# Attention value products of a decoder: one sequence after the other, or both alternating

## Chip, cores and metric

The kernel runs on one NeuronCore of a Trainium2 chip. The metric is the device time of one execution in microseconds (us), lower is better. TensorE (PE in the profile, PEld for its weight loads) multiplies, VectorE (DVE), ScalarE (ACT) and GpSimd (POOL) do the element-wise work, SyncE (SP) issues the transfers.

## What is computed

A decoder layer over x of 32 sequences, 64 tokens, 128 features: a convolution block, then causal cross attention with 16 heads of 64, then a mixture of 32 experts, each followed by a layer norm. Only the attention is touched:

```python
q = (x @ Wq + bq).reshape(b, tq, H, DQ)
kv = ctx @ Wkv + bkv                      # k and v, H heads of 64 each
scores = jnp.einsum('bqhd,bkhd->bhqk', q, k) / jnp.sqrt(64.)
scores = jnp.where(causal, scores, -inf)
attn = jax.nn.softmax(scores, axis=-1)
out = jnp.einsum('bhqk,bkhd->bqhd', attn, v).reshape(b, tq, H * DV)   # the value products
return out @ Wo + bo
```

All operands of the scores and of the value products are float32.

## The kernel before

A tile is two sequences (2 x 64 tokens on 128 partitions); there are 16 tiles (NT). Each engine has a hand-written program; they meet only through semaphores, and each engine works strictly in its own order. Attention is a software pipeline: `att_steps` calls `step` for n = 0 to 18, and step n works on tile n (`t`), n-1 (`t1`), n-2 (`t2`) and n-3 (`t3`). Even steps do the projections for two tiles at once, so the pattern repeats every two steps.

TensorE's order in one step is: in even steps eight blocks k = 0 to 7 of key and query projections (through the helper `split`, lines 1074 to 1076, three matmuls each for two column blocks); the values of `t1` (again 1074 to 1076, moving 512 columns); the output projection of `t3` (line 1297, 16 matmuls); eight transposes of the attention weights of `t2` (line 1305); in some steps four transposes of expert weights (line 1319); the scores of `t` (line 1338); the value products of `t2` (line 1348); one transpose of the normed `t3` (line 1355). A projection block k writes PSUM bank k % 4, so it waits until ScalarE (keys, line 637) or VectorE (queries, line 977) has emptied that bank two blocks earlier.

The path of a tile through the other engines after its scores: VectorE masks the two halves (line 1050) and takes the row maximum (1052); GpSimd subtracts it (509); ScalarE takes the exponential (653); VectorE sums and inverts (991 to 995) in the next step; GpSimd scales (499); TensorE transposes (1305); ScalarE copies the transposed weights to SBUF (662); TensorE makes the value products (1348) into PSUM banks 4 and 5; ScalarE copies each bank to SBUF (670); TensorE projects (1297) in the step after. Then VectorE adds the residual and takes statistics (1008 to 1012), GpSimd makes the inverse deviation (492, 494), VectorE norms (1001), TensorE transposes (1355), ScalarE copies twice (674, 675). In steps 8 to 15 VectorE also runs the expert routing (lines 829 to 895) in pieces between these. In steps 16 to 18 (the drain) the first units of the expert layer are mixed in.

A value product has 64 keys and 64 features, so it uses a quarter of TensorE's array: the partitions of its keys choose the upper or lower rows (first or second sequence, `b`), the partitions of its output the left or right columns (even or odd head). The trace has two weight loads and two matmuls for each float32 product, so a tile has 64 of each. In the kernel before, the 16 heads of the first sequence come first (upper rows, left and right columns in turn, all into bank 4), then those of the second (lower rows, bank 5). The semaphore `pe_o` rises after each sequence, and ScalarE's first copy waits for the first rise.

Of the kernel before, what the change touches and what calls it, by code (L numbers as in the profile page):

```python
# [16 lines left out]
B, S, D = 32, 64, 128  # L17
NT = B * S // P
H, DK = 16, 64
# [65 lines left out]
def decoder(nc, const_cols, consts, x, ctx, mask, lam_re, lam_im, c_re, c_im, skip_d, ln_g, ln_b,  # L85
            wq, bq, wkv, bkv, wo, bo, gate_w, e_bias, up_w, down_w, sh_up, sh_down, out):
    with ExitStack() as stack:
        def sb(name, shape, dt=F32):
            return stack.enter_context(nc.sbuf_tensor(name, shape, dt))
# [12 lines left out]
        def con(name, rows=P):  # L102
            a, n = const_cols[name]
            return cst[0:rows, a:a + n]
# [4 lines left out]
        def bank(n, k=1):  # L109
            return psum[:, n:n + k, :].rearrange("p a b -> p (a b)")  # L110
# [17 lines left out]
        at = [att_b[:, s * H * S:(s + 1) * H * S].rearrange("p (h q) -> p h q", h=H) for s in range(2)]  # L128
# [14 lines left out]
        v_sl = [sb(f"v{s}", [P, H, DK]) for s in range(2)]  # L143
# [85 lines left out]
        def sems(names):  # L229
            return [stack.enter_context(nc.semaphore(n)) for n in names.split()]  # L230
# [8 lines left out]
        pool_sub, act_exp, dve_sum, dve_guard, dve_rinv, pool_norm, pe_o, act_ot = sems("pool_sub act_exp dve_sum dve_guard dve_rinv pool_norm pe_o act_ot")  # L239
# [829 lines left out]
        def _(pe):  # L1069
            mm, tr = nc.tensor.matmul, nc.tensor.transpose  # L1070

            def split(out, w, v):

                mm(out, w[0], v[0], start=True, stop=False)  # L1074
                mm(out, w[1], v[0], start=False, stop=False)  # L1075
                return mm(out, w[0], v[1], start=False, stop=True)  # L1076
# [55 lines left out]
            for i, name in enumerate(("ker_a", "ker_b")):  # L1132
                last = mm(bank(1)[:, i * P:(i + 1) * P], con(name, S), kern_gamma, start=True, stop=True)
# [100 lines left out]
            def step(q, s):  # L1234
                t, t1, t2, t3, t4 = (Tile(q, s, lag) for lag in range(LAGS + 2))
# [15 lines left out]
                if t.live:  # L1251
                    if s % 2 == 0:

                        for k in range(HP):
# [15 lines left out]
                            for i in range(2):  # L1270
# [3 lines left out]
                                last = split(bank(k % 4)[:, i * 2 * P:(i + 1) * 2 * P], [part[:, block] for part in w], [part[:, tokens] for part in v])  # L1274
# [12 lines left out]
                if t3.live:  # L1287
# [8 lines left out]
                    for c in range(HP):  # L1296
                        last = mm(res, ot[t3.two][:, c, :], wo_sb[:, c, :], start=c == 0, stop=c == HP - 1)  # L1297
                    last.then_inc(pe_wo, 1)
                if t2.live:
# [4 lines left out]
                    for c in range(HP):  # L1304
                        last = tr(bank(4, 2)[:, c * P:(c + 1) * P], sm[t2.slot][:, c, :, :].rearrange("p b k -> p (b k)"), ident)  # L1305
# [19 lines left out]
                if t.live:  # L1325
# [3 lines left out]
                    for b in range(2):  # L1329
# [6 lines left out]
                        for h in range(H):  # L1336
                            rows = slice(h % 2 * DK, (h % 2 + 1) * DK)
                            last = mm(bank(2 + b)[(h % 2) * S:(h % 2 + 1) * S, (h // 2) * S:(h // 2 + 1) * S], qt[rows, h // 2, tokens], kt[rows, h // 2, tokens], start=True, stop=True)  # L1338
                        last.then_inc(pe_s, 1)
                if t2.live:  # L1340

                    if not t.live:
                        pe.wait_ge(act_at, t2.n(1, 1))
                        pe.wait_ge(dve_v, t2.n(2, 2))
                    for b in range(2):
                        keys = slice(b * S, (b + 1) * S)
                        for h in range(H):
                            last = mm(bank(4 + b)[(h % 2) * DK:(h % 2 + 1) * DK, (h // 2) * S:(h // 2 + 1) * S], v_sl[t2.two][keys, h, :], at[t2.two][keys, h, :], start=True, stop=True)  # L1348
                        last.then_inc(pe_o, 1)
                if t3.live:  # L1350

                    pe.wait_ge(dve_x2, t3.n(1, 1))
# [8 lines left out]
                if n >= NT:  # L1361
                    units_of(unit, n, 1)

            att_steps(step)

            ffn_steps(unit, tail)
# [22 lines left out]
```

## Time and profile before

| | |
|---|---|
| median of 3 runs | 401.85 us (401.30 to 402.36) |
| the profiled execution | 401.35 us, its span 399.6 us |
| PE / PEld busy | 345.0 / 275.6 us of the span |
| DVE / ACT / POOL busy | 299.3 / 207.1 / 224.9 us |
| value products, 16 tiles | lines 1348: 1024 weight loads and 1024 matmuls |
| mean granted TensorE clock | 0.968 of full speed |

The span is what the profiler saw from the first to the last instruction; 1.75 us of the execution lie around it. Busy times are unions: two matmuls in the array at one time count once. Ends of matmuls are modelled by the profiler, starts are recorded.

### The profile page before, as it was taken

The page shows a single profiled execution, that of the slowest core. Times are in us where ns is not written, and L with a number is a line of the kernel's source. Part 1 is how long each engine was busy: PE and PEld are TensorE (multiplying, and loading weights), DVE is VectorE, ACT ScalarE, POOL GpSimd, SP SyncE. Part 2 cuts the span into 40 slices and gives each one's busy share as a digit, 9 for nine tenths or more (in the row PEclk, how much of TensorE's full clock was granted, in tenths as well). Part 3 has the DMA queues.
Part 4 walks back from the last instruction along what each step waited for, and adds up shares of the span by engine and source line. Part 5 has one row for each costly group of instructions (what it writes and reads, how often), then busy time and mean ns, then how long its engine had stood idle before and what let it go on. Part 6 is the DMA issues. An engine that isn't in the chain of part 4 may idle for free.

```text
span 399.6 us, 9114 instructions
## 1 busy us (share of the span) xinstructions
PE 345.0 (86%) x3621; PEld 275.6 (69%) x3621; DVE 299.3 (75%) x646; ACT 207.1 (52%) x390; POOL 224.9 (56%) x247
## 2 busy tenths in 40 slices
PE   0498888999999898997989959998779879999991
PEld 0225577999999798896988958676446456777760
DVE  3978795776666878878788774774998968888951
ACT  3344273444645265243452547665466666786661
POOL 0457374545647166262542636595547657897891
PEclk9999998999999999999999989999698989999997
DMA  3980040000000000000000000000000000010010
GB/s 77 352 217 15 0 121 2 15 2 17 2 2 16 0 16 2 2 3 0 4 2 2 2 2 2 2 0 0 3 0 0 1 28 1 0 28 0 0 30 27
DMA packets 11853, 9.92 MB, mean 25 GB/s; under 512 B 1401, under 2 KB 10402, under 8 KB 11810
## 3 DMA queue, kind: packets, MB, share of 16 engines
q1 hardware_dynamic: 11810, 9.33, 8.2%
q8 instruction: 29, 0.48, 0.5%
q14 instruction: 14, 0.11, 0.1%
HBM read 8.28 MB, written 1.05 MB: 23 GB/s over the span
## 4 chain that ended last, share of the span: by engine, by line
PE 55%; DVE 23%; POOL 7%; ACT 7%; issue 5%; DMA 1%; SPq 1%; DVEq 0%; ACTq 0%; POOLq 0%
PE psum L1074 7%; PE psum L1075 6%; PE psum L1076 6%; PE psum L1338 6%; PE psum L1297 5%; PE psum L1348 3%; PE psum L1187 3%; PE psum L1188 3%; PE psum L1189 3%; DVE cst L991 3%; PE psum L1305 3%; PE psum L1211 2%; POOL att_a L509 2%; PE psum L1093 2%; DVE cst L1052 2%
## 5 line engine op out<-in xcount | busy, mean ns | idle before, releaser
L467 POOL TENSOR_TENSOR parts<-nat,parts 128x512 fp32r<-128x512 f32 x48 | 62.3, 1308 | 18.9 <-ACT parts L629 15.0
L1074 PE MATMUL psum<-parts 128*128 128x256 f32 (+1 forms) x160 | 53.0, 331 | 11.2 <-DVE att_d L977 7.2
L607 ACT ACTIVATE att_d<-psum 128x512 f32<-128x512 f32 x63 | 37.7, 599 | 28.8 <-PE psum L1076 28.0
L1075 PE MATMUL psum<-parts 128*128 128x256 f32 (+1 forms) x160 | 49.8, 311 | 0.0
L1076 PE MATMUL psum<-parts 128*128 128x256 f32 (+1 forms) x160 | 49.8, 311 | 0.0
L935 DVE TENSOR_TENSOR att_d<-psum,att_d 128x512 f32<-128x512 f32 x55 | 37.9, 689 | 15.1 <-ACT att_d L607 14.9
L492 POOL TENSOR_TENSOR lnst<-lnst,eps 128x1 f32<-128x1 f32 x16 | 3.0, 190 | 73.9 <-DVE lnst L1012 73.9
L1187 PE MATMUL psum<-parts 128*128 128x512 f32 x72 | 40.1, 557 | 4.4 <-DVE att_d L911 2.8
L1074 PEld LDWEIGHTS psum<-parts 128*128 128x128 f32 x160 | 31.6, 198 | 16.5 <-DVE att_d L977 10.2
L509 POOL TENSOR_TENSOR att_a<-att_a,cst 128x1024 f32<-128x1024 f32 x16 | 30.5, 1909 | 21.1 <-DVE cst L1052 21.1
L662 ACT ACTIVATE att_b<-psum 128x1024 f32<-128x1024 f32 x16 | 16.4, 1025 | 47.6 <-PE psum L1305 47.6
L467 POOL TENSOR_TENSOR parts<-att_b,parts 128x512 fp32r<-128x512 f32 x24 | 30.9, 1292 | 12.1 <-ACT parts L629 12.1
L1074 PE MATMUL psum<-x2t_hi,parts 128*128 128x512 f32 x72 | 31.9, 443 | 5.9 <-DVE nat L927 3.2
L1338 PE MATMUL psum<-att_d 64*64 64x64 f32 x1024 | 34.9, 220 | 1.3 <-DVE att_d L977 0.9
L1338 PEld LDWEIGHTS psum<-att_d 64*64 64x64 f32 x1024 | 31.8, 135 | 5.0 <-issue 4.3
L670 ACT ACTIVATE att_c<-psum 128x512 f32<-128x512 f32 x32 | 19.1, 599 | 27.6 <-PE psum L1348 27.6
L499 POOL TENSOR_TENSOR att_a<-att_a,cst 128x1024 f32<-128x1024 f32 x16 | 30.4, 1902 | 3.7 <-DVE cst L995 3.7
L1297 PEld LDWEIGHTS psum<-wo_sb,att_c 128*128 128x128 f32 x256 | 31.3, 193 | 1.5 <-issue 0.3
L1076 PEld LDWEIGHTS psum<-parts 128*128 128x128 f32 x160 | 31.2, 195 | 1.6
L629 ACT ACTIVATE parts<-nat 128x512 fp32r<-128x512 f32 x48 | 29.9, 623 | 4.6 <-DVE nat L927 2.7
L1075 PEld LDWEIGHTS psum<-parts 128*128 128x128 f32 x160 | 31.4, 196 | 0.6
L1297 PE MATMUL psum<-wo_sb,att_c 128*128 128x128 f32 x256 | 31.4, 276 | 0.0
(236 smaller groups left out, 869.8 us busy)
## 6 DMA issues: line engine op xcount, KB each, us to landing
x_sb<-x SPq DMA_DIRECT2D x4, 256.0 KB, 5.7
ctx<-ctx SPq DMA_DIRECT2D x16, 64.0 KB, 1.9
out<-att_d SPq DMA_DIRECT2D x4, 256.0 KB, 2.5
att_a<-L_xattn_Wq SPq DMA_DIRECT2D x1, 512.0 KB
att_a<-L_xattn_Wkv SPq DMA_DIRECT2D x1, 512.0 KB
att_c<-L_xattn_Wkv SPq DMA_DIRECT2D x1, 512.0 KB, 6.6
bv_b<-L_xattn_bkv SPq DMA_DIRECT2D x1, 512.0 KB, 7.3
wo_sb<-L_xattn_Wo SPq DMA_DIRECT2D x1, 512.0 KB, 9.1
```

Of the source, the lines that this page charges most:

```text
L467: tt(in_lo[c % 3], inner_sl[c % IN_SLOTS], f32(in_hi[c % IN_SLOTS]), ALU.subtract).then_inc(pool_inlo, 1)
L499: tt(m, m, over(st[:, 3, :], [P, H, S], 2), ALU.mult).then_inc(pool_norm, 1)
L509: tt(m, m, over(st[:, 0, :], [P, H, S], 2), ALU.subtract).then_inc(pool_sub, 1)
L607: activation(relu_sl[c % 3], bank(h_bank(g, c)), ACT.Relu).then_inc(act_relu, 1)
L629: activation(in_hi[c % IN_SLOTS], inner_sl[c % IN_SLOTS], ACT.Copy).then_inc(act_inhi, 1)
L935: tt(prod_sl[c % 3], bank(share_bank(g, c)), relu_sl[c % 3], ALU.mult).then_inc(dve_prod, 1)
L1074: mm(out, w[0], v[0], start=True, stop=False)
L1075: mm(out, w[1], v[0], start=False, stop=False)
L1076: return mm(out, w[0], v[1], start=False, stop=True)
L1187: mm(bank(DOWN), weight(NC + c, 1, 0), in_hi[c % IN_SLOTS], start=c == 0, stop=False)
L1297: last = mm(res, ot[t3.two][:, c, :], wo_sb[:, c, :], start=c == 0, stop=c == HP - 1)
L1338: last = mm(bank(2 + b)[(h % 2) * S:(h % 2 + 1) * S, (h // 2) * S:(h // 2 + 1) * S], qt[rows, h // 2, tokens], kt[rows, h // 2, tokens], s ...
```

## The change

The 32 value products of a tile are issued in one loop in which the two sequences alternate. Four neighbours are: upper rows and left columns, lower rows and right columns, lower rows and left columns, upper rows and right columns, that is, the four quarters of the array, and then the next two heads. The products, their operands and their places in PSUM are the same. The two rises of `pe_o` by one are replaced by one rise by two at the end, so ScalarE's copies of both banks wait for the last product.

```diff
-                    for b in range(2):
+                    for i in range(2 * H):
+                        b, h = (i + i // 2) % 2, i // 4 * 2 + i % 2
                         keys = slice(b * S, (b + 1) * S)
-                        for h in range(H):
-                            last = mm(bank(4 + b)[(h % 2) * DK:(h % 2 + 1) * DK, (h // 2) * S:(h // 2 + 1) * S], v_sl[t2.two][keys, h, :], at[t2.two][keys, h, :], start=True, stop=True)
-                        last.then_inc(pe_o, 1)
+                        last = mm(bank(4 + b)[(h % 2) * DK:(h % 2 + 1) * DK, (h // 2) * S:(h // 2 + 1) * S], v_sl[t2.two][keys, h, :], at[t2.two][keys, h, :], start=True, stop=True)
+                    last.then_inc(pe_o, 2)
```

## Rows read from the trace of the kernel before

**Rows 1.** The page: span, busy time and share of each engine.
```profile
span 399.6 us, 9114 instructions
PE 345.0 (86%) x3621; PEld 275.6 (69%) x3621; DVE 299.3 (75%) x646; ACT 207.1 (52%) x390; POOL 224.9 (56%) x247
```

**Rows 2.** The page: shares of the chain that ended last, by line.
```profile
PE psum L1074 7%; PE psum L1075 6%; PE psum L1076 6%; PE psum L1338 6%; PE psum L1297 5%; PE psum L1348 3%; PE psum L1187 3%; PE psum L1188 3%; PE psum L1189 3%; DVE cst L991 3%; PE psum L1305 3%; PE psum L1211 2%; POOL att_a L509 2%; PE psum L1093 2%; DVE cst L1052 2%
```

**Rows 3.** Value products, grouped by line and form: busy us, mean ns, idle before.
```profile
L1348 PE MATMUL psum<-att_b,v 64*64 64x64 f32 x1024 | 31.4, 220 | 0.0
```

**Rows 4.** The chain in order of time: start, length, what; one tile's scores.
```profile
43.47 2.08 PE psum L1338 x64
```

**Rows 5.** Timeline (start, length, engine, line): value products of two tiles, an output projection.
```profile
70.41 1.86 PE L1348 MATMUL psum<-att_b,v 64*64 64x64 f32 x63
...
197.69 1.95 PE L1297 MATMUL psum<-wo_sb,att_c 128*128 128x128 f32 x16
...
241.38 1.91 PE L1348 MATMUL psum<-att_b,v 64*64 64x64 f32 x64
```

**Rows 6.** Timeline of two steps, from an even step's scores to its successor's projections.
```profile
70.63 0.69 DVE L1050 TENSOR_TENSOR att_a<-psum,maskb 128x512 f32<-128x512 f32 x1 [0.49 <-PE psum L1338]
72.65 1.91 POOL L509 TENSOR_TENSOR att_a<-att_a,cst 128x1024 f32<-128x1024 f32 x1 [6.64 <-DVE cst L1052]
75.68 1.22 DVE L991 TENSOR_REDUCE cst<-att_a 128x16 f32<-128x1024 f32 x1 [0.27 <-ACT att_a L653]
79.12 0.41 DVE L1001 TENSOR_SCALAR cst<-psum,lnst 128x128 f32<-128x128 f32 x1 [0.94 <-POOL lnst L494]
82.06 1.91 POOL L509 TENSOR_TENSOR att_a<-att_a,cst 128x1024 f32<-128x1024 f32 x1 [1.11 <-DVE cst L1052]
84.96 1.07 ACT L637 ACTIVATE att_d<-psum 128x512 f32<-128x512 f32 x2
85.64 0.35 PE L1074 MATMUL psum<-parts 128*128 128x256 f32 x1
```

**Rows 7.** Timeline, PE: projection matmuls that had waited, their idle time and releaser.
```profile
62.82 0.39 PE L1074 MATMUL psum<-parts 128*128 128x256 f32 x1 [1.38 <-ACT att_d L637]
...
132.63 0.38 PE L1074 MATMUL psum<-parts 128*128 128x256 f32 x1 [0.81 <-DVE att_d L977]
...
182.89 0.38 PE L1074 MATMUL psum<-parts 128*128 128x256 f32 x1 [1.05 <-ACT att_d L637]
209.46 0.39 PE L1074 MATMUL psum<-parts 128*128 128x256 f32 x1 [1.13 <-DVE att_d L977]
```

**Rows 8.** PE's waits from 117 to 217 us: total, times, longest.
```profile
PE psum L1074 <- DVE att_d L977: 6.6, 8, 1.2
```

**Rows 9.** Stretches: length, busy of PE, PEld, DVE, ACT, POOL, granted clock, DMA.
```profile
60.00:63.40 3.40, 1.56 (x10) 1.36 (x11) 2.09 (x3) 2.03 (x3) 2.42 (x2) 1.00 0.00 0
63.40:66.80 3.40, 3.40 (x14) 3.03 (x13) 1.98 (x6) 0.60 (x1) 1.91 (x1) 0.50 0.00 0
206.70:210.10 3.40, 2.27 (x19) 2.07 (x18) 3.26 (x10) 2.03 (x3) 1.33 (x2) 1.00 0.00 0
210.10:213.50 3.40, 2.57 (x19) 2.10 (x18) 3.30 (x8) 0.60 (x1) 0.00 (x0) 1.00 0.00 0
```

**Rows 10.** Timeline of the drain's first value products and what follows.
```profile
242.23 0.60 ACT L593 ACTIVATE parts<-psum 128x512 fp32r<-128x512 f32 x1
242.71 1.23 ACT L670 ACTIVATE att_c<-psum 128x512 f32<-128x512 f32 x2
243.39 0.60 PE L1319 MATMUL psum<-cst,nat 128*128 128x128 f32 x4
243.99 0.28 ACT L675 ACTIVATE x2t_hi<-psum 128x128 fp32r<-128x128 f32 x1
244.53 0.75 PEld L1297 LDWEIGHTS psum<-wo_sb,att_c 128*128 128x128 f32 x5
```

**Rows 11.** The chain in order of time behind the drain's second value products.
```profile
250.20 1.05 ACT att_c L670 x2
```

## Prediction

> **What bounds the kernel now.** I read first the page's busy times: TensorE has 345.0 us of work in a span of 399.6 us, more than any other engine, and weight loads 275.6 us [rows 1]. A change that takes matmul time away looks promising by that number. Then the shares of the chain that ended last: the value products, line 1348, hold 3% of it [rows 2], 12.0 us of 399.6, although they keep TensorE busy for 31.4 us [rows 3]. So at most some six of sixteen blocks lie on the chain at all. The third view is the timeline of the steps where the chain names TensorE without a break, 62.8 to 116.8 us, and there the reader is to see that TensorE is tied with a second path. Follow a tile from its scores [rows 6]: VectorE masks the second half at 70.63 as soon as the scores end and takes the maximum; GpSimd starts at 72.65 on that maximum; the exponential ends just before VectorE's sum at 75.68, which waited for it (0.27 us); residual and statistics follow directly; VectorE's norm at 79.12 waited 0.94 us for GpSimd's inverse deviation; masks and maximum of the next tile follow directly; GpSimd starts at 82.06 on that maximum; the exponential follows it; ScalarE's key copy at 84.96, a pair of 1.07 us, sits behind the exponential in its queue, so the first of the pair ends near 84.96 + 1.07 / 2 = 85.50. TensorE's block k = 6, which needs that copy, starts at 85.64. Nothing stands between these links, and none is a value product. TensorE arrives, after two blocks of value products, at the very time at which the other path is ready.
>
> The fourth view is the waits of TensorE. From 117 to 217 us, where routing fills VectorE, it waits eight times for queries, 6.6 us in all [rows 8]; the longest 1.2; single ones are 0.81 and 1.13 us, and one for keys is 1.05 us [rows 7]. In 206.70 to 210.10 us VectorE is busy for 3.26 of 3.40 us, TensorE for 2.27 [rows 9]. In these steps TensorE is early already.
>
> **The change, part by part.**
>
> *Order of the products.* Sixteen blocks of 64 matmuls. One full-array matmul of the same type with twice the columns takes (1.95 - 0.28) / 15 = 0.111 us from start to start (0.28 being about the length of the last) [rows 5]; half of that, 0.056 us, is what one with 64 columns would take alone. The scores, which use two diagonal quarters throughout, do 64 in 2.08 us [rows 4], less the 0.22 us of the last one [rows 3]: 1.86 / 64 = 0.029 us each. So two quarters work at once now. Do four? The value products of the drain, alone in the array, need 1.91 us [rows 5], 0.17 us less than the scores. The only difference in use of the array is that they pass from the upper to the lower rows in the middle, where lower quarters can begin while upper ones finish. That gain of about 6 x 0.029 us shows work in more than two quarters. Bounds: at two quarters the block stays at 1.91 - 0.22 = 1.69 us of starts; at four it takes 64 x 0.029 / 2 = 0.93 us. I take the lower bound, because the middle of the block already shows the overlap: 0.76 us less per block, 12.2 us of TensorE work.
>
> Here a rule of the Trainium skill speaks against the change. "TensorE: Matmul & The Clock Gate", section "Wait — 56ns, not 53.3ns?", says that matmul starts never follow closer than about 25 ns, however few the columns. By it a block would need 64 x 25 ns = 1.6 us, an estimate from that page, and nearly nothing would be saved. The whole drain block averages 1.69 / 64 = 26.4 ns [rows 5], which agrees with the page only until one sees that its two halves run at 29 ns and its middle faster.
>
> *Where 0.76 us per block goes.* In the tied steps TensorE reaches block k = 6 after two shorter blocks, 1.5 us earlier, and waits there for the key copy at 84.96: gain zero, because that copy depends on the scores two steps back and on nothing that TensorE now does sooner. The cover is VectorE's and GpSimd's path; if it were 1.5 us shorter, the gain would be 1.5 us per two steps. In the four routed pairs the waits of [rows 7] grow instead by 1.2 to 1.5 us (the smaller where the transpose of line 1355 finds the norm not yet there): gain zero again.
>
> In the drain no such path stands beside the first block, 241.38 us. TensorE's transposes at 243.39 could begin 0.76 us earlier, but they need ScalarE's copy that started at 242.23 and took 0.60, so 242.88 us with the hand-over: 0.5 us gained. The output projection, loads at 244.53, needs the copy at 243.99, which stands behind the two output copies [rows 10]. These two take 1.23 us now, the second waiting for TensorE; behind one another they take 1.05 [rows 11]. So that copy comes 0.18 us earlier and ends at 244.09; the projection starts at about 244.13, **0.4 us** early. At the second drain block ScalarE already does both copies in 1.05 us after other work [rows 11], so it adds nothing.
>
> *The single rise.* ScalarE's first copy loses its head start of half a block. Cost: the pair ends 1.05 us after the products in place of about 0.6, 0.45 later; but the products end 0.76 sooner, so the pair still ends 0.3 us sooner. That cover is the shorter block; if the block keeps its length, the delay shows in the drain, 0.45 us. Behind the wait on ScalarE stand the copies of the normed tile, which the next output projection waits for; TensorE has the values' six matmuls in between.
>
> *Longer waits and the clock.* At 60.00 to 63.40 us TensorE was busy 1.56 of 3.40 us, with a wait of 1.38 us in it; the granted clock was 1.00 there and 0.50 in the next 3.40 us, that is, it fell from 2.4 to 1.2 GHz [rows 7, 9]. At 206.70 to 210.10, with 2.27 us busy, it was 1.00 and stayed so in the next 3.40 us [rows 9]. The four routed waits (0.81, 1.2, 1.05, 1.13 us) become 2.0 to 2.6 us; a stretch like the last one keeps about 2.27 - 1.3 = 1.0 us of work, less than before the fall seen. Price of a fall: 3.4 us at half clock lose 1.7 us of work; of that the next wait swallows (6.6 - 0.81 - 1.20 - 1.13) / 5 = 0.69 us, the mean of the other five [rows 7, 8]. Net 1.0 us. Bounds: no fall, 0; a fall at all four, 4.0. Where a fall lands within a wait isn't fixed by the kernel, so I take a third of four, 1.3 us.
>
> **Sum.** 401.35 (profiled execution) - 0.4 + 1.3 = 402.25, say 402.2 us. The median of the runs is 0.5 us above that execution, inside the 1.2 us (0.3%) that a measurement of this kernel can tell from no change.
>
> **Rivals.**
> - *The clock holds.* The waits only grow. 401.35 - 0.4 = 400.9 us. For it: a wait of 1.13 us did not lower the clock [rows 7, 9]. Against: they more than double. 0.20.
> - *The clock falls in three or four routed pairs:* the other side. Place: blocks k = 4 to 7 of steps 8, 10, 12 and 14. It decides from the third fall: 400.9 + 3.0 = 403.9, four give 404.9. 0.16.
> - *The saving comes through.* The chain's 12.0 us are 12.0 / 1.86 = 6.4 blocks, each giving 0.76: 401.35 - 4.9 = 396.5 us. Against: the second path of [rows 6] has no slack to give. For: the chain's own naming. 0.12.
> - *Starts have a limit of their own* near 26 ns, or the quarters do not overlap further: the blocks stay, the late copy costs 0.45 in the drain: 401.8 us. 0.12. The page's rule above is this case.
>
> **Chances.** The forecast, one or two falls, 401.9 or 402.9 us, has 0.40; one fall is no change, two lie on the edge. Faster: most of the third rival and a little of the first, 0.15. Slower: the second rival and a third of the forecast, 0.28. No change: 0.57. The range from 400.3 to 404.2 us leaves out the third rival and the four falls, together under 0.2.
>
> **What would show it.** Right: line 1348 takes about 1.1 us per tile in the timeline, its busy sum falls from 31.4 to about 19 us; TensorE's waits at line 1074 for lines 637 and 977 grow by about 10 us in all; steps of the attention keep their period (scores at 70.6 and 93.6 us); stretches at a granted clock of 0.50 appear between 130 and 216 us. Wrong: waits that do not grow while the scores move forward, which means that I have read a tie where VectorE had room; or a block that stays near 1.9 us.

## The result, and the profile after

The changed kernel took 399.70 us, the median of five runs (399.25 to 400.81); the kernel before, five times beside it, 401.85 (401.30 to 402.36). The ratio is 0.9951, with a 95% interval from 0.9932 to 0.9969: faster by about half a per cent. The prediction of 402.2 us, no change, with a range from 400.3 to 404.2, was wrong. In a second comparison, below, the changed kernel took 400.60 us and the same pair stood at 0.9972 (0.9956 to 0.9989): the direction is the same, the gain of the medians 0.8 us in place of 2.15.

The profiled execution of the changed kernel took 400.81 us, the slowest of its five, its span 399.0 us against 399.6. First the page: span, engines, and the chain by engine and by line.

```profile
span 399.0 us, 9114 instructions
...
PE 335.4 (84%) x3621; PEld 264.8 (66%) x3621; DVE 300.1 (75%) x646; ACT 204.6 (51%) x390; POOL 225.3 (56%) x247
...
PE 44%; DVE 28%; POOL 12%; ACT 9%; issue 5%; DMA 1%; SPq 1%; DVEq 0%; ACTq 0%; POOLq 0%
PE psum L1074 6%; POOL att_a L509 5%; PE psum L1076 5%; PE psum L1075 5%; PE psum L1338 4%; DVE cst L1052 4%; PE psum L1297 4%; DVE cst L991 3%; DVE att_a L1050 3%; PE psum L1187 3%; ACT att_a L653 3%; PE psum L1188 3%; PE psum L1189 3%; PE psum L1211 2%; PE psum L1093 2%
```

TensorE lost 9.6 us of busy time [rows 1] and the span 0.6. Line 1348 has left the chain's list [rows 2], and GpSimd's line 509 and VectorE's 1052 have moved up: the second path of [rows 6] now bears the loop. The value products by form, and TensorE's waits from 117 to 217 us:

```profile
L1348 PE MATMUL psum<-att_b,v 64*64 64x64 f32 x1024 | 19.2, 220 | 0.0
```

```profile
PE psum L1074 <- DVE att_d L977: 8.4, 6, 2.4
PE psum L1074 <- ACT att_d L637: 2.0, 1, 2.0
```

The products need 19.2 us in place of 31.4 [rows 3], 12.2 less. The longest wait grew from 1.2 to 2.4 us [rows 8]. The timeline of the changed kernel, scores and values of two even steps, and behind it the scores of the same steps in the kernel before:

```profile
68.43 2.27 PE L1338 MATMUL psum<-att_d 64*64 64x64 f32 x62
...
70.59 1.10 PE L1348 MATMUL psum<-att_b,v 64*64 64x64 f32 x62
...
91.45 2.27 PE L1338 MATMUL psum<-att_d 64*64 64x64 f32 x62
...
93.61 1.10 PE L1348 MATMUL psum<-att_b,v 64*64 64x64 f32 x62
```

```profile
68.25 2.27 PE L1338 MATMUL psum<-att_d 64*64 64x64 f32 x61
...
91.27 2.27 PE L1338 MATMUL psum<-att_d 64*64 64x64 f32 x61
```

A block of values takes 1.10 us in place of 1.86 [rows 5], and yet the next scores come 23.02 us after the last, at the times of before within 0.2 us. So far the prediction holds. What it didn't foresee shows when the span is cut into stages at four marks: VectorE's norm of 79.12 us [rows 6], its norm of 228.14 us, ScalarE's copy of unit 8 (line 607, 261.89 us; the units, counted from 0, are the pieces in which the expert layer is worked through) and that of unit 29 (330.53 us). The times are those of the kernel before; each mark is the same instruction in every kernel.

| us | to the loop's norm | loop, to 228 | drain, to unit 8 | expert layer, to unit 29 | to the end |
|---|---|---|---|---|---|
| before | 79.12 | 149.02 | 33.75 | 68.63 | 69.05 |
| after | 79.30 | 149.88 | 34.31 | 66.44 | 69.09 |
| difference | +0.18 | +0.86 | +0.56 | -2.19 | +0.04 |

The sum is -0.55 us. The loop got slower, as the forecast would have it, the drain stage got slower too, where it had 0.4 us less, and the gain stands in a stage that the change doesn't touch. The granted clock is the next view. First the changed kernel, stretches with its columns (length, busy time of PE, PEld, DVE, ACT, POOL with the number of instructions, granted clock, DMA share and GB/s), then the kernel before.

```profile
155.84:159.25 3.41, 1.20 (x10) 1.20 (x11) 3.27 (x12) 2.03 (x3) 0.78 (x2) 1.00 0.00 0
159.25:162.66 3.41, 3.41 (x15) 3.10 (x14) 3.20 (x8) 0.60 (x1) 0.00 (x0) 0.50 0.00 0
207.04:210.45 3.41, 1.11 (x9) 0.91 (x8) 3.31 (x9) 2.03 (x3) 1.65 (x2) 1.00 0.00 0
210.45:213.86 3.41, 3.41 (x18) 3.41 (x17) 3.27 (x8) 0.60 (x1) 0.00 (x0) 0.50 0.00 0
234.34:237.75 3.41, 2.70 (x10) 2.25 (x11) 0.92 (x3) 1.54 (x2) 0.15 (x1) 0.50 0.00 0
237.75:241.17 3.42, 3.42 (x17) 3.32 (x16) 2.39 (x5) 0.00 (x0) 0.00 (x0) 0.50 0.00 0
282.30:289.10 6.80, 4.58 (x19) 2.98 (x20) 6.37 (x11) 3.55 (x7) 4.45 (x4) 1.00 0.01 4
299.20:302.61 3.41, 3.41 (x12) 2.72 (x11) 3.31 (x13) 0.00 (x0) 2.23 (x2) 0.50 0.00 0
322.80:326.20 3.40, 2.34 (x16) 2.00 (x17) 2.69 (x6) 2.13 (x5) 1.30 (x1) 1.00 0.00 0
```

```profile
234.06:237.47 3.41, 3.41 (x12) 2.84 (x13) 1.20 (x1) 1.54 (x2) 0.00 (x0) 0.50 0.02 5
237.47:240.88 3.41, 3.41 (x31) 3.27 (x29) 2.37 (x8) 0.76 (x1) 0.59 (x2) 1.00 0.00 0
281.85:288.67 6.82, 6.07 (x15) 3.81 (x14) 6.65 (x14) 2.98 (x5) 3.61 (x4) 0.50 0.01 4
298.91:302.33 3.42, 3.42 (x13) 2.42 (x11) 3.24 (x12) 0.04 (x1) 2.52 (x2) 0.50 0.00 0
322.81:326.22 3.41, 3.26 (x12) 2.58 (x13) 1.87 (x4) 1.56 (x5) 1.28 (x1) 0.50 0.00 0
```

The reader is to see three things. In the loop two of the four routed pairs have a stretch at 0.50 (1.2 GHz) behind a stretch in which TensorE was busy for 1.20 or 1.11 of 3.41 us: that was forecast. Ahead of the drain the stretch at 0.50 is twice as long as before. And in the expert layer the kernel before runs 13.65 us at 0.50 (6.82 + 3.42 + 3.41), the changed one 3.41. Over the whole span neither has more of it: up to 390 us each has 20.5 us at 0.50, and the mean granted clock is 0.968 and 0.969. The stretches lie in other places.

### The profile page after: what moved, and what is told of

It is laid out like the page before. It is cut to its first block, busy times and chain, and to the rows that moved or that the text cites. A ratio compares the mean times of both kernels' runs of the same rounds, so it can differ in the third digit from the quotient of the medians.

```text
span 399.0 us, 9114 instructions
## 1 busy us (share of the span) xinstructions
PE 335.4 (84%) x3621; PEld 264.8 (66%) x3621; DVE 300.1 (75%) x646; ACT 204.6 (51%) x390; POOL 225.3 (56%) x247
## 4 chain that ended last, share of the span: by engine, by line
PE 44%; DVE 28%; POOL 12%; ACT 9%; issue 5%; DMA 1%; SPq 1%; DVEq 0%; ACTq 0%; POOLq 0%
PE psum L1074 6%; POOL att_a L509 5%; PE psum L1076 5%; PE psum L1075 5%; PE psum L1338 4%; DVE cst L1052 4%; PE psum L1297 4%; DVE cst L991 3%; DVE att_a L1050 3%; PE psum L1187 3%; ACT att_a L653 3%; PE psum L1188 3%; PE psum L1189 3%; PE psum L1211 2%; PE psum L1093 2%
## 5 line engine op out<-in xcount | busy, mean ns | idle before, releaser
L1074 PE MATMUL psum<-parts 128*128 128x256 f32 (+1 forms) x160 | 54.2, 339 | 16.2 <-DVE att_d L977 9.0
L1076 PE MATMUL psum<-parts 128*128 128x256 f32 (+1 forms) x160 | 51.3, 320 | 0.0
L1075 PE MATMUL psum<-parts 128*128 128x256 f32 (+1 forms) x160 | 51.2, 320 | 0.0
L1074 PEld LDWEIGHTS psum<-parts 128*128 128x128 f32 x160 | 32.9, 206 | 21.1 <-DVE att_d L977 11.1
L1187 PE MATMUL psum<-parts 128*128 128x512 f32 x72 | 39.2, 544 | 3.8 <-DVE att_d L911 2.4
L1074 PE MATMUL psum<-x2t_hi,parts 128*128 128x512 f32 x72 | 31.0, 430 | 7.6 <-DVE nat L927 3.4
L1297 PEld LDWEIGHTS psum<-wo_sb,att_c 128*128 128x128 f32 x256 | 32.2, 200 | 2.7 <-issue 1.3
L1076 PEld LDWEIGHTS psum<-parts 128*128 128x128 f32 x160 | 32.6, 204 | 1.7
L1075 PEld LDWEIGHTS psum<-parts 128*128 128x128 f32 x160 | 32.7, 204 | 0.8
L1297 PE MATMUL psum<-wo_sb,att_c 128*128 128x128 f32 x256 | 32.9, 284 | 0.3 <-DVE parts L801 0.3
L670 ACT ACTIVATE att_c<-psum 128x512 f32<-128x512 f32 x32 | 17.4, 598 | 25.8 <-PE psum L1348 25.8
```

The source lines that it names most:

```text
L1187: mm(bank(DOWN), weight(NC + c, 1, 0), in_hi[c % IN_SLOTS], start=c == 0, stop=False)
```

## The experiments

Two theories stood at first. **A**: of the shorter value products only the drain's two blocks reach the end; the rest of the difference is where stretches at 0.50 fall on matmuls. **C**: the saving comes through in the loop, hidden in the first profile by the falls at 159 and 210 us. Later **B** (the expert layer's gain comes from collisions of VectorE and GpSimd) and **D** (the changed drain itself does it) joined as rivals. All runs of one job share the chip and the runs of the kernel before.

**The changed kernel again.** No edit.

> The changed kernel once more, unchanged. Theory A (the expert layer): attention gains nothing by the shorter value products and ends up to 2 us later; what is gained is gained behind 250 us, 0.7 us in the drain and about 2.2 us between 288 and 330 us, as fewer stretches at granted clock 0.50 fall on matmuls and fewer routing operations of VectorE collide with GpSimd. Then the time is 399.7 us within 0.6, and a second profile shows the last value block at 248 to 251 us as before and the gain behind it. Theory C (the saving comes through in the loop, and the first profile, the slowest of five runs, hid it behind two stretches at clock 0.50): a profile without those stretches shows the scores of steps 10 to 14 0.5 to 1.5 us earlier than before and the last value block 1 to 2 us earlier.

Measured: 400.60 us, twelve runs (398.90 to 401.75), the kernel before 401.39, 31 runs (399.75 to 402.55); ratio 0.9972 (0.9956 to 0.9989). That is 0.3 us above the upper end of theory A's range. Its profile has stages of 149.91, 34.19 and 66.44 us: those of the first profile within 0.12. The loop is again no faster, the gain again in the expert layer. The two stretches at 0.50 are there again, at 159 and 210 us, so C's condition, a profile without them, isn't met yet. A second reading comes from the runs themselves, each of which has its mean granted clock: the kernel before has spans of 398.0 to 398.2 us at 0.981, 399.1 to 400.0 at 0.968 and 400.4 to 400.8 at 0.965; the changed one 397.1 to 398.2 at 0.972 and 0.973, 398.6 to 398.9 at 0.969 and 399.8 to 400.0 at 0.960. Most of the spread of one and the same kernel goes with the clock, and it is as wide as the difference looked for. The changed kernel's two medians differ for that reason: four of its first five runs were of the group at 0.972 and 0.973, but four of these twelve.

**Parts of the change.** The new order where a condition holds, the old one elsewhere, and the single rise everywhere:

```diff
-                        b, h = (i + i // 2) % 2, i // 4 * 2 + i % 2
+                        b, h = ((i + i // 2) % 2, i // 4 * 2 + i % 2) if not t.live else divmod(i, H)
```

`not t.live` is true in the drain alone; the second kernel has `t.live` there, the third `False`.

> The new order in the two drain steps alone (tiles 14 and 15), the old order in the loop. The single rise of two is in all steps. Theory A: the loop runs as before, two blocks in the drain are 0.75 us shorter and 0.7 us of that is kept: 401.1 us, unless the shift of the expert layer by 0.7 us moves a stretch at clock 0.50, which is worth 1.5 us either way. Theory C: 401.1 as well, but then the loop alone must give the other 1.4 us.

> The new order in the steps of the loop alone, the old order in the two drain steps. Theory A: no gain in the loop; 401 to 402.5 us, by where the stretches at clock 0.50 fall in the expert layer. Theory C: the loop gives most of it, 400.2 to 400.5 us.

> The old order everywhere, with only the rise moved: one rise of two after the last product in place of one rise for each sequence. Theories A and C alike: the copy of the first sequence starts 0.87 us later, in a gap of ScalarE in the loop, and in the drain up to 0.6 us late: 401.9 to 402.4 us. If it is below 401.3, the new signal and not the order makes the gain.

Measured: drain alone 400.09 us (ratio 0.9965, 0.9951 to 0.9979), loop alone 403.80 (1.0050, 1.0033 to 1.0067), rise alone 402.59 (1.0033, 1.0013 to 1.0053). By these medians the drain gives all of it, the loop costs rather than gives, and the late signal costs by itself. The loop stage is 149.44 us with the rise alone, 0.42 more than before: the covering shorter block is missing. Of the loop alone, the profile has 0.86 us more than before in the loop and 1.72 more in the drain stage, where the stretch at 0.50 is longer and the late signal uncovered. The drain in the timeline, first the rise alone, then the drain alone:

```profile
242.84 1.91 PE L1348 MATMUL psum<-att_b,v 64*64 64x64 f32 x64
244.79 1.09 ACT L670 ACTIVATE att_c<-psum 128x512 f32<-128x512 f32 x2 [0.51 <-PE psum L1348]
...
246.36 2.02 PE L1297 MATMUL psum<-wo_sb,att_c 128*128 128x128 f32 x16
```

```profile
241.80 1.16 PE L1348 MATMUL psum<-att_b,v 64*64 64x64 f32 x64
...
243.12 1.11 ACT L670 ACTIVATE att_c<-psum 128x512 f32<-128x512 f32 x2
...
244.74 2.00 PE L1297 MATMUL psum<-wo_sb,att_c 128*128 128x128 f32 x16
```

From values to output projection: 3.52 us with the rise alone, 2.94 with the new order. Against theory A the drain alone came out 1.0 us low, inside the 1.5 that it allowed for one stretch; the loop alone came out 1.3 above its range and the rise alone 0.2. The stretches at 0.50 differ between runs: the drain alone was profiled in one of its slower runs, 401.31 us at 0.968, while seven of its twelve ran at 0.977 or above. They are what the next runs must remove.

**The clock held up.** Extra matmuls in TensorE's long waits; their products go to PSUM that nothing reads, so they leave no work out and only keep TensorE busy. Shown are the edits with the loop's old order, three matmuls ahead of k = 6; with the new order they are seven:

```diff
+            def fill(out, count, w, v):
+                for _ in range(count):
+                    mm(out, w, v, start=True, stop=True)
...
+                            if k == 6 and n in (8, 10, 12, 14):
+                                pe.wait_ge(act_ot, t3.n(2, 2))
+                                fill(bank(4), 3, wq_hi[:, 0:P], x1t_hi[:, 0:512])
...
                     pe.wait_ge(act_whi, 14)
+                    pe.wait_ge(act_ot, t3.n(2, 2))
+                    fill(bank(4), 12, wq_hi[:, 0:P], x1t_hi[:, 0:512])
                     shares(1)
...
+                if (g, c) in ((1, 0), (1, 1)):
+                    pe.wait_ge(act_sig, 3)
+                    fill(bank(FIN), (10, 4)[c], weight(0, 1, 0), x2t_hi[:, 0:512])
...
+                if (g, c) == (1, LAG + 1):
+                    fill(bank(FIN), 10, weight(0, 1, 0), x2t_hi[:, 0:512])
...
+                        if k == 2:
+                            fill(bank(comb_bank(k)), 10, weight(0, 1, 0), x2t_hi[:, 0:512])
```

> The order of the kernel before, with extra matmuls in TensorE's long waits, whose products go to PSUM that nothing reads (3 ahead of block k = 6 of steps 8, 10, 12 and 14; 12 ahead of the shares of step 16; 10, 4, 10 and 10 in four waits of the expert layer between 278 and 323 us). Theory A (what decides between the two kernels behind 228 us, beside the drain, is how many stretches at granted clock 0.50 fall on matmuls): the clock stays at 1.00 from 70 us until the last matmul and the time falls by the price of the stretches at 234, 282, 299 and 323 us, about 1.0 + 0.7 + 0.3 + 1.5 = 3.5 us: 397.5 to 399 us. Theory B (the expert layer's gain comes from which operations of VectorE and GpSimd collide there, whatever TensorE's clock): the clock stays up, but the time stays above 400 us.

> The changed kernel with the same extra matmuls (7 in place of 3 ahead of block k = 6, as those waits are longer). Theory A: with the clock out of play, only the two blocks of the drain are left of the change: 0.7 to 0.8 us less than the kernel before with extra matmuls, so 396.8 to 398.3 us. Theory C (the loop gives something too, that the falls at 159 and 210 us hide): 1.5 us or more less than the kernel before with extra matmuls, and scores of steps 10 to 14 earlier than in it. Theory B: any difference between -2.5 and +1 us.

> The kernel before with the new order and the single rise in the two drain steps alone, the old order with two rises in the loop, and the same extra matmuls as the kernel before with them. Theory A: the same time as the changed kernel with extra matmuls, within 0.3 us, since the loop gives nothing. Theory C: slower than that by 0.8 us or more.

> The changed kernel with extra matmuls only ahead of block k = 6 of the four steps, nothing behind 217 us. Theory A: the falls at 159 and 210 us vanish, with them 0.4 us each, so attention up to 228 us is level with the kernel before; behind it the stretches at 0.50 stay, so the time is that of the changed kernel less 0.8 us, give or take the 1.5 us of a stretch that the shift moves: 398.8 to 400.5 us. Theory C: the scores of steps 10 to 14 come 0.5 us or more before those of the kernel before.

Measured: order of before 396.67 us (ratio 0.9879, 0.9858 to 0.9900), drain alone 395.63 (0.9855, 0.9831 to 0.9878), changed kernel 400.44 (1.0008, 0.9980 to 1.0036), changed kernel with the loop's extra matmuls alone 404.81 (1.0087, 1.0059 to 1.0115). B falls: with the clock up the expert layer of before needs 64.81 us in place of 68.63. The first came out 0.8 us below A's range, although one stretch at 0.50 was left, at 184 us. The drain alone was expected level with the changed kernel and is 4.8 us faster, because the last two missed A's ranges, by 2.1 and 4.3 us. A timeline of the changed kernel with all extra matmuls says why:

```profile
132.58 0.38 PE L1074 MATMUL psum<-parts 128*128 128x256 f32 x1 [1.93 <-DVE att_d L977]
...
133.40 1.78 PE L1088 MATMUL psum<-parts 128*128 128x512 f32 x7
135.01 0.28 PE L1074 MATMUL psum<-parts 128*128 128x256 f32 x1
```

The wait of 1.93 us ends, one block of six matmuls follows, and only then the seven extra ones (line 1088): the wait is ahead of k = 5, not of k = 6. The extra matmuls stood behind it and were plain work. The loop took 154.08 us with them.

**The clock held up, in the right place.** Without the loop's extra matmuls in three kernels; in the fourth six of them, ahead of the block that waits:

```diff
-                            if k == 6 and n in (8, 10, 12, 14):
+                            if n in (8, 10, 12, 14) and k == (4 if n == 12 else 5):
```

> The kernel before with the extra matmuls behind 228 us alone (step 16 and the expert layer). The three extra matmuls ahead of block k = 6 stood in the wrong place: in the profile TensorE waits ahead of k = 4 or 5 there, so they only added work, and with them came a fall at 184 us that cost 1.4 us. Theory A: without them attention runs as in the kernel before, and behind it the clock stays up: 395.2 to 396.4 us. Theory B has fallen with the last runs. Rival: the time stays at 396.7, that is, the fall at 184 us was there for another reason.

> The same with the new order and the single rise in the two drain steps alone. Theory A: 0.7 to 1.0 us less than the kernel before with the late extra matmuls, 394.4 to 395.5 us. A version that beats both kernels by 1.2% or more.

> The changed kernel with the late extra matmuls alone: its longer waits in steps 8 to 14 stay empty. Theory A: one to three stretches at 0.50 in the routed pairs, 0.4 us each, and the drain's gain: level with the drain-only order plus 0.4 to 1.2 us, 395 to 396.5 us. Theory C: faster than the drain-only order.

> The changed kernel with the late extra matmuls and six more in each of the four routed pairs, ahead of the block that waits (k = 5 in steps 8, 10 and 14, k = 4 in step 12). They take 6 x 0.234 = 1.4 us of waits of 2.2 to 2.6 us. Theory A: no stretch at 0.50 in the routed pairs, scores of the loop at the times of the kernel before within 0.2 us, and a time level with the drain-only order within 0.3 us. Theory C: faster than the drain-only order by 0.8 us or more.

| extra matmuls behind 228 us, and | median us (ratio, interval) | loop | drain | expert layer | at 0.50 in the loop |
|---|---|---|---|---|---|
| old order | 396.13 (0.9873, 0.9847 to 0.9900) | 149.70 | 32.44 | 64.80 | 3.4 us |
| new order in the drain | 395.78 (0.9859, 0.9832 to 0.9886) | 149.11 | 31.72 | 64.77 | none |
| new order everywhere | 396.07 (0.9868, 0.9841 to 0.9895) | 150.04 | 31.70 | 64.80 | 6.8 us |
| the same, six matmuls in four waits | 395.08 (0.9845, 0.9818 to 0.9872) | 149.09 | 31.71 | 64.79 | none |

The stages of this table, one profiled run for each row, settle the main question. With no stretch at 0.50 the loop takes 149.09 us with the new order and 149.11 with the old: it gains nothing. The extra matmuls in the loop don't hide a gain, for TensorE still waits behind all four groups of them, 0.55 to 0.97 us; one of these waits:

```profile
157.52 0.39 PE L1074 MATMUL psum<-parts 128*128 128x256 f32 x1 [0.97 <-DVE att_d L977]
```

The drain takes 31.70 to 31.72 us with the new order and 32.44 with the old: **0.73 us, the whole effect of the change on the path that sets the end**. The extra matmuls aren't needed to see it: from the copy of unit 0 to that of unit 8 none of the sixteen profiles has a stretch at 0.50. The nine with the new order in the drain take 19.86 to 19.91 us there, the five with the old order and two rises 20.63 to 20.65, the two with the old order and the single rise 21.06 and 21.07. C falls. The expert layer is the same everywhere.

The medians alone would not have settled it. The drain alone is 0.35 us faster than the old order, where A expected 0.7 to 1.0, and its 395.78 us lie above A's range. Everywhere is 0.29 us slower than that, where A expected 0.4 to 1.2. The last row is 0.70 us faster than the drain alone, where A expected them level within 0.3 and C asked for 0.8; but in the profiles that difference lies ahead of the loop, 78.77 against 79.35 us to its first norm, the second with a stretch at 0.50 at 63 us and the first without. The old order met its range, but the stretch at 184 us, put down to the extra matmuls ahead of k = 6, is there without them: that part of its expectation was wrong.

The last of them is 1.5% faster than the kernel before beside it; the order of the loop has no part in that. Its stretches, where the changed kernel without extra matmuls had 0.50:

```profile
158.00:161.40 3.40, 2.62 (x20) 2.14 (x18) 3.30 (x8) 0.60 (x1) 0.00 (x0) 1.00 0.00 0
209.40:212.80 3.40, 2.89 (x21) 2.41 (x20) 3.26 (x8) 0.60 (x1) 0.00 (x0) 1.00 0.00 0
...
278.00:289.00 11.00, 9.58 (x40) 6.08 (x39) 10.46 (x25) 6.40 (x12) 7.14 (x6) 1.00 0.01 1
298.00:305.00 7.00, 7.00 (x31) 4.79 (x29) 6.76 (x13) 6.03 (x12) 5.67 (x5) 1.00 0.01 2
320.00:326.00 6.00, 6.00 (x31) 4.28 (x29) 4.43 (x7) 5.05 (x12) 4.30 (x4) 1.00 0.16 44
```

**Why the changed kernel met fewer stretches at 0.50 in the expert layer.** The kernel before, delayed ahead of unit 9 and otherwise unchanged (nine matmuls, then four):

```diff
+                if (g, c) == (0, 9):
+                    pe.wait_ge(act_x2t, 2 * NT)
+                    fill(bank(FIN)[:, 0:3 * P], 9, weight(0, 1, 0), x2t_hi[:, 0:3 * P])
                 up(g, c)
```

> The kernel before with nine extra matmuls of 384 columns, about 1.5 us of TensorE, ahead of unit 9 of the expert layer, whose products go to PSUM that nothing reads. Theory A (only the time at which the expert layer runs decides which of its matmuls meet a stretch at 0.50): the units from 9 on come 1.5 us later, as in the two profiles of the changed kernel; the stretches at 282 and 323 us vanish and 2.2 us come back: 400 to 401.5 us in the profile, no slower than the kernel before although it does 1.5 us more. Rival D (the changed drain itself does it): the stretches stay and the time is 402.5 to 403.2 us.

> The same with four such matmuls, about 0.7 us. Theory A: between the two; the profiles so far have no run at this place, so either 402.1 us (the stretches stay) or about 400 us (they vanish). Rival D: 402.1 us.

Measured: long 402.71 us (ratio 1.0022, 0.9998 to 1.0046), short 401.56 (1.0012, 0.9993 to 1.0032), the kernel before 401.53. The long delay's median is what D expected, not A, though five of its twelve runs, at 400.37 to 400.92 us, were in A's range; the short one's is neither of the two times that A named, 400 and 402.1. The profiles say more. The short one put unit 9 and what follows 0.72 us later, and by unit 29 all of it is back: a stage of 68.62 us against 68.63. Its stretches:

```profile
281.86:285.27 3.41, 3.25 (x7) 1.86 (x7) 3.08 (x4) 1.23 (x2) 2.79 (x3) 0.50 0.00 0
285.27:288.68 3.41, 3.20 (x14) 2.23 (x14) 3.27 (x9) 2.70 (x5) 1.53 (x2) 1.00 0.03 7
322.82:326.23 3.41, 3.19 (x11) 2.51 (x12) 1.87 (x4) 1.56 (x5) 1.28 (x1) 0.50 0.02 5
```

The second half of what was 0.50 from 281.85 to 288.67 us is at 1.00 now: 0.72 us of added work cost nothing. The long delay added 1.61 us and ended 0.83 later, with the same half gone. So a delay alone does take a stretch away, and D falls as the only cause; in its profile the drain alone, with the changed drain, kept all 13.65 us at 0.50 in the expert layer (68.77 us). But neither delay took the one at 323 us. Why not, a comparison of the nine profiles without extra matmuls behind 228 us suggests. In each a stretch at 0.50 begins near 300 us. Measured from unit 8's copy, the delay included, it begins 35.18, 35.56 and 35.70 us behind it in three profiles of the new order (one of them with extra matmuls in the loop), 36.17 and 36.22 in the two delayed ones, and 37.02 to 37.97 in the kernel before and the three with a part of the change. The first three have 3.4 us at 0.50 in this stage, the two have 10.2, the four 13.6. The later the layer stands against that stretch, the less it loses; the delays landed between. That row of nine is an argument, not a trial: a delay that reaches 35.7 wasn't tried. The long delay's profile shows one thing more. Up to 262 us it is the kernel before, and yet it has a stretch at 0.50 at 184 us and one of 6.83 us at 232, which the first profile of that kernel has not: where stretches fall differs between executions of the same instructions.

## Why the prediction was wrong, step by step

- *Order of the products:* right. 0.76 us less per block and 12.2 us in all were forecast; 0.76 (1.86 to 1.10 in the loop) and 12.2 (31.4 to 19.2) came. The rival of a start limit near 26 ns is out: 64 matmuls of the drain, 1.16 us with the last one's 0.22, start every (1.16 - 0.22) / 63 = 14.9 ns on average; the trace's single starts come in fours 6 to 7 ns apart, then 38 ns later the next four. In the kernel before they come in pairs 6 to 7 ns apart, so its single starts already spoke against that limit. The rule of the Trainium skill behind it ("TensorE: Matmul & The Clock Gate", section "Wait — 56ns, not 53.3ns?"), that starts are never closer than about 25 ns, does not hold for four quarters in turn; the measurement decides.
- *Tied steps and waits:* right in effect, the loop gains nothing (149.09 against 149.11 us). The waits of line 1074 for 637 and 977 grew from 7.6 to 12.7 us between 68 and 228 us, by 5.1, not by "about 10"; two stretches at 0.50, in which TensorE stays busy on less work, took another 3.4.
- *Drain:* half right. For the first block 0.4 us was forecast; from values to output projection it is 3.38 us before and 2.93 after, 0.45 (0.26 by the projection's weight loads). For the second, "it adds nothing" was the step that failed in this part. The rows, first of after, then of before:

```profile
243.72 1.16 PE L1348 MATMUL psum<-att_b,v 64*64 64x64 f32 x64
...
246.65 2.01 PE L1297 MATMUL psum<-wo_sb,att_c 128*128 128x128 f32 x16
...
250.65 1.16 PE L1348 MATMUL psum<-att_b,v 64*64 64x64 f32 x64
...
253.96 1.95 PE L1297 MATMUL psum<-wo_sb,att_c 128*128 128x128 f32 x16
```

```profile
244.76 1.95 PE L1297 MATMUL psum<-wo_sb,att_c 128*128 128x128 f32 x16
...
248.69 1.91 PE L1348 MATMUL psum<-att_b,v 64*64 64x64 f32 x64
...
252.34 0.10 PEld L1211 LDWEIGHTS psum<-u_sb,att_a 96*128 96x128 bf16 x1 [0.28 <-issue]
...
252.35 1.98 PEld L1297 LDWEIGHTS psum<-wo_sb,att_c 128*128 128x128 f32 x16
252.58 1.95 PE L1297 MATMUL psum<-wo_sb,att_c 128*128 128x128 f32 x16
```

  I went by ScalarE's copies, which came no sooner. But the projection's loads at 252.35 follow the share matmul of the unit ahead of them, 252.34, without a wait: TensorE's own queue was the limit there, so the shorter block counts in full at first, 3.89 to 3.31 us. Some is lost behind it, and the two blocks together leave 0.73 us at the copy of unit 8.
- *The single rise:* right for the drain. Free where the block is shorter; 0.45 us forecast where the cover is gone, and with the rise alone the drain lost 0.43 us (1.46 to 1.89 us late, from the copy of unit 0 to that of unit 8). That it costs the old order 0.42 us in the loop too was not foreseen.
- *The clock in the loop:* place and number right, one or two falls, two found, in the profiles of the changed kernel, of its repeat and of the loop alone at the same places (159 and 210 us), with the late extra matmuls at 158 and 185; none of the nine profiles with the old order in the loop has one near 159 or 210. The price was mis-sized: 1.0 us each was forecast, but the loop takes 149.88 to 150.04 us with two and 149.09 with none, 0.4 to 0.5 each. The waits of the next blocks swallow more of a fall than the mean of 0.69 us that I used.
- *The sum:* here the prediction failed. "401.35 - 0.4 + 1.3" leaves all behind the loop as it was but for the drain; what the stretches at 0.50 there cost, and could give back, was put at nothing without a reason. The profile of before runs 13.65 us of the expert layer at 0.50, which the clock row of its page and a table of stretches would have shown me, and that is worth 68.63 - 64.80 = 3.83 us there. Whatever moves this stage can win or lose part of it. In the profiled execution the terms I lacked are -2.19 us in the expert layer, and +1.29 in the drain stage (34.31 - 33.75 + 0.73) for the longer stretch at 234 us, all of it ahead of the drain's first values: from the norm at 228 us to the copy of unit 0 it is 13.12 us before and 14.41 after. With the measured 0.18 + 0.86 ahead of the drain and -0.73 in it that makes -0.59, for -0.55 measured; this is the table of stages in other words, not a test of it.
- *How far outside the range:* in part chance. The profiled run, 400.81 us, and the second median, 400.60, lie within 400.3 to 404.2; 399.70 does not. The four other runs of the first five, 0.8 to 1.6 us faster, were not profiled. Their mean clock, 0.972 and 0.973 against 0.969, means some 2.4 to 3.2 us less at 0.50, an estimate from (0.003 to 0.004) x 399 / 0.5, about one stretch; which one is not shown.

So the drain's 0.73 us is shown, by five kernels with the new order there and the clock held up (31.70 to 31.72 us) against two with the old (32.44 and 32.45), and by the sixteen profiles from unit 0 to unit 8. That stretches at 0.50 make the rest is shown for their price, by the same kernels. Why the changed kernel, in both its profiles, met fewer of them in the expert layer is shown in part: the time at which the layer runs matters, and whether that is all stays open.

## What to carry to other kernels

Where a wait of TensorE grows, look at the granted clock of every later stage too, not only of the stage that waits: here a delay of 0.72 us took one stretch at half clock away, and the changed kernel, whose expert layer ran 1.6 us later, met 10.2 us less of them there. A comparison of two kernels that differ by less than 1% then measures in part where such stretches fall. Fill the long waits with matmuls that nothing reads, in both kernels, and compare again: the stages of the profiles then give the change its own price, and here the matmuls brought 5.7 us (401.87 to 396.13), some eight times the 0.73 of the change itself. Put them ahead of the very block that waits, for one block later they are work like any other.

## What the hardware showed that I had not expected

- Four neighbours in four quarters start every 14.9 ns on average, half of the 29 ns for two; float32 matmuls with 64 columns, 1024 of them in 19.2 us.
- 46 matmuls more in the kernel before (12, 10, 4, 10 and 10) made it 1.3% faster: 396.13 in place of 401.87 us, ratio 0.9873.
- 13.65 us at 0.50 cost 3.83 us of the expert layer, 3.41 us cost 66.44 - 64.80 = 1.64: the price of a stretch depends on its place. A likely reason, not tested, is whether TensorE is what the stage waits for; VectorE was busy for 6.65 of 6.82 us at 281.85.
- One and the same kernel spreads by 2.8 us (399.75 to 402.55), and its spans go for the most part with its mean clock: 398.0 us at 0.981, 400.4 at 0.965. Two runs beside the first extra matmuls are exceptions, with 398.3 us at 0.964.
